# New operation orders for all engines in a fused attention and feed-forward kernel, and 12 more unread products on TensorE

### Which function is being tuned?

```python
# x: (8, 256, 128) float32
x = layernorm(x + dilated_attention(x))   # every second token, 16 heads of 8, softmax over 64 keys
y = x
for l in range(2):                        # two layers, 8 heads of 64, window of 64
    h = shift_token(y)                    # second half of the features from the token before
    q, k, v = split(h @ wqkv[l], 3)
    q, k = rotary_xpos(l2norm(q) * q_scale[l], l2norm(k) * k_scale[l])
    y = y + local_attention(q, k, v) @ wo[l]
    h = layer_norm(shift_token(y), ln_g[l], ln_b[l]) @ w1[l] + b1[l]
    a, g = split(h, 2)
    y = y + (a * gelu(g)) @ w2[l] + b2[l]
return layernorm(x + y)
```

### Which lines change?

On each of TensorE, ScalarE, VectorE and GpSimd the rounds ahead of the loops, together with the first stage, are now one straight list of calls with an order of its own, and so are the rounds behind the loops. The two loops get an order each (`body` and `late`). Waits that stood between the stages are moved into the functions that need them. SyncE's list is as it was. `keep_clock` (a product of a tile of zeros, which nobody reads) gets the bank as an argument and is called for 29 products in place of 17; the 12 more are the last six calls of it below.

```diff
+            def walk(eng, body, late):
             with eng.Fori(FULL, LAST_NORM) as u:
-                body(u, False)
+                body(u)
             with eng.Fori(LAST_NORM, STEPS - 1) as u:
-                body(u, True)
-            for u in range(STEPS - 1, STEPS + 3):
-                body(u, True)
+                late(u)
...
 TensorE, the loop's order:
-                transpose_o(o, 0)
-                transpose_q(p, 0)
-                transpose_k(p, 0)
-                project_o(o, 0)
-                transpose_h2(f)
-                transpose_p(o, 1, 0)
-                scores(p, 0)
-                transpose_p(o, 1, 1)
-                ffn_up(f, 0)
...
+                transpose_q(p, 0)
+                transpose_k(p, 0)
+                transpose_o(o, 0)
+                transpose_p(o, 1, 0)
+                transpose_p(o, 1, 1)
+                project_o(o, 0)
+                scores(p, 0)
+                transpose_h2(f)
+                attend(o, 1)
+                ffn_up(f, 0)
...
 TensorE, the beginning:
-            for b in range(BATCH - 1):
-                a_scores(b + 1)
-                a_transpose(b + 3)
-                a_values(b)
-            a_values(BATCH - 1)
-            pe.wait_ge(s_wlo, 3)
-            pe.wait_ge(s_bf, 5)
-            pe.wait_ge(s_wts, 16 * WTS_DMAS)
-            body(-1, False)
-            body(0, False)
-            shift_of_biases()
...
+            a_scores(7)
+            a_values(6)
+            transpose_h(0)
+            keep_clock(4, bank_s[:, 0, :])
+            project(0, 0, 0)
+            project(0, 0, 1)
+            project(0, 0, 2)
+            keep_clock(1, bank_s[:, 0, :])
+            project(0, 1, 0)
+            keep_clock(2, bank_s[:, 0, :])
+            project(0, 1, 2)
+            project(0, 1, 1)
+            transpose_h(1)
+            keep_clock(3, bank_s[:, 0, :])
+            a_values(7)
+            project(1, 0, 0)
+            project(1, 0, 1)
+            project(1, 0, 2)
+            keep_clock(2, bank_s[:, 0, :])
+            transpose_k(0, 0)
+            transpose_q(0, 0)
+            shift_of_biases()
...
 VectorE, the beginning:
-            dve.wait_ge(s_rot, DEPTH * TILES * 4)
-            body(-1, False)
-            a_shares(1)
-            body(0, False)
-            shift_biases()
-            a_statistics(1)
-            body(1, False)
-            a_normalize(1)
-            walk(dve, body, 2)
...
+            sum_squares(0, 1)
+            a_shares(1)
+            rotate(1, 0, 0)
+            copy_kT(0, 0)
+            copy_qT(0)
+            rotate(1, 0, 1)
+            a_statistics(1)
+            sum_squares(1, 0)
+            row_min(0, 0)
+            a_normalize(1)
+            copy_kT(0, 1)
+            rotate(1, 1, 0)
...
 TensorE, the end:
+            attend(15, 0)
+            transpose_o(15, 0)
+            transpose_p(15, 1, 0)
+            transpose_p(15, 1, 1)
+            project_o(15, 0)
+            transpose_h2(14)
+            attend(15, 1)
+            ffn_up(14, 0)
...
+            ffn_down(14)
+            transpose_h2(15)
+            ffn_up(15, 0)
+            ffn_up(15, 1)
+            ffn_up(15, 2)
+            ffn_down(15)
```

More of the change, by code:

```diff
@@ new lines, in _ @@
+            a_spread(0)
+            a_spread(1)
+            rotary_tables(0)
+            a_spread(2)
+            a_spread(3)
+            rest_of_wqkv(0, 0)
+            rest_of_wqkv(0, 1)
+            a_spread(4)
+            a_spread(5)
+            rotary_tables(1)
+            a_spread(6)
+            a_power(0)
+            a_spread(7)
+            rest_of_wqkv(0, 2)
+            add_rotated(0, 0, 0)
+            add_rotated(0, 0, 1)
+            add_rotated(0, 1, 0)
+            inverse_norms(0, 0)
@@ new lines, in _ @@
+            normalize(0, 0, 0)
+            normalize(0, 0, 1)
+            inverse_norms(0, 1)
+            normalize(0, 1, 0)
+            add_rotated(0, 1, 1)
+            normalize(0, 1, 1)
+            add_rotated(1, 0, 0)
+            add_rotated(1, 0, 1)
+            a_power(1)
+            inverse_norms(1, 0)
+            normalize(1, 0, 0)
+            normalize(1, 0, 1)
+            rest_of_w1(0)
+            rest_of_w1(1)
+            add_rotated(1, 1, 0)
+            add_rotated(1, 1, 1)
@@ new lines, in _ @@
+            rest_of_wqkv(1, 0)
+            inverse_norms(1, 1)
+            add_rotated(2, 0, 0)
+            normalize(1, 1, 0)
+            normalize(1, 1, 1)
+            add_rotated(2, 0, 1)
+            inverse_norms(2, 0)
+            rest_of_wqkv(1, 1)
+            normalize(2, 0, 0)
+            rest_of_wqkv(1, 2)
+            normalize(2, 0, 1)
+            add_rotated(2, 1, 0)
+            add_bias(0)
+            reciprocal_deviation(0)
+            inverse_norms(2, 1)
+            normalize(2, 1, 0)
@@ L594, in a_transpose @@
             def a_transpose(b):
+                if b == 0:
+                    pe.wait_ge(s_const, 16 * CONST_DMAS)
+                for piece, (first, _) in enumerate(A_PIECES):
+                    if b == first:
+                        pe.wait_ge(s_ax[piece], 16)
                 if exists(b - 1):
@@ L692, in project @@
                 bank, done = [(bank_q, s_q_ps), (bank_k, s_k_ps), (bank_v, s_v_ps)][which]
+                if not exists(n - 1):
+                    pe.wait_ge(s_wlo, which + 1)
                 pe.wait_ge(s_hT, n + 1)
@@ L828, in project_o @@
                     pe.wait_ge(x_ready, BATCH + n)
+                if t == 0 and not exists(n - 1):
+                    pe.wait_ge(s_wts, 16 * WTS_DMAS)
                 for j in range(BLOCKS):
@@ new lines, in body, with late @@
+                scores(p, 1)
+                transpose_p(p, 0, 1)
+                project(u, 1, 2)
+                attend(p, 0)
+                transpose_h(u + 1)
+            def late(u):
+                p, o, f = u - 1, u - 2, u - 3
+                transpose_q(p, 0)
+                transpose_k(p, 0)
+                transpose_o(o, 0)
+                transpose_p(o, 1, 0)
+                transpose_p(o, 1, 1)
+                project_o(o, 0)
+                transpose_h2(f)
+                scores(p, 0)
+                ffn_up(f, 0)
+                ffn_up(f, 1)
+                ffn_up(f, 2)
+                project(u, 0, 0)
+                attend(o, 1)
+                transpose_q(p, 1)
+                project(u, 0, 1)
+                transpose_k(p, 1)
+                ffn_down(f)
+                transpose_o(o, 1)
+                project(u, 1, 0)
+                project(u, 0, 2)
+                transpose_p(p, 0, 0)
+                project_o(o, 1)
+                project(u, 1, 1)
+                transpose_p(p, 0, 1)
+                scores(p, 1)
+                project(u, 1, 2)
+                attend(p, 0)
+                transpose_h(u + 1)
@@ new lines, in _ @@
+            keep_clock(5, bank_o)
+            a_transpose(0)
+            keep_clock(4, bank_o)
+            a_transpose(1)
+            a_scores(0)
+            a_transpose(2)
+            keep_clock(8, bank_o)
+            a_scores(1)
+            a_transpose(3)
+            a_values(0)
+            a_scores(2)
+            a_transpose(4)
+            a_values(1)
+            a_scores(3)
+            a_transpose(5)
+            a_values(2)
+            a_scores(4)
+            a_transpose(6)
@@ new lines, in _ @@
+            project(1, 1, 1)
+            transpose_p(0, 0, 1)
+            transpose_p(0, 0, 0)
+            scores(0, 1)
+            transpose_q(1, 0)
+            transpose_k(1, 0)
+            project(2, 0, 1)
+            attend(0, 0)
+            project(2, 0, 0)
+            project(2, 0, 2)
+            transpose_p(0, 1, 0)
+            transpose_p(0, 1, 1)
+            scores(1, 0)
+            transpose_o(0, 0)
+            project(2, 1, 0)
+            project_o(0, 0)
+            project(2, 1, 2)
@@ new lines, in _ @@
+            transpose_k(14, 0)
+            transpose_o(13, 0)
+            transpose_p(13, 1, 0)
+            transpose_p(13, 1, 1)
+            project_o(13, 0)
+            transpose_h2(12)
+            scores(14, 0)
+            ffn_up(12, 0)
+            ffn_up(12, 1)
+            ffn_up(12, 2)
+            project(15, 0, 0)
+            project(15, 0, 1)
+            attend(13, 1)
+            transpose_q(14, 1)
+            project(15, 0, 2)
+            transpose_k(14, 1)
+            project(15, 1, 0)
@@ new lines, in _ @@
+            project(15, 1, 1)
+            ffn_down(12)
+            transpose_o(13, 1)
+            scores(14, 1)
+            transpose_p(14, 0, 0)
+            project_o(13, 1)
+            transpose_p(14, 0, 1)
+            attend(14, 0)
+            transpose_q(15, 0)
+            project(15, 1, 2)
+            transpose_k(15, 0)
+            transpose_o(14, 0)
+            transpose_p(14, 1, 0)
+            transpose_p(14, 1, 1)
+            scores(15, 0)
+            transpose_h2(13)
+            project_o(14, 0)
```

(286 more changed lines are left out.)

494 lines of the change are left out of this document (214 added, 280 removed).

### What did one profiled run look like?

One profiled execution on the slowest core, in us unless ns is written; L12 is line 12 of the kernel. 1 busy time (PEld: TensorE's weight loads), 2 busy tenths in 40 slices (PEclk: granted clock), 3 DMA queues, 4 the chain that ended last, 5 costly groups with the idle time before them and its releaser, 6 DMA issues.

```text
span 434.5 us, 13221 instructions
## 1 busy us (share of the span) xinstructions
PE 380.1 (87%) x4450; PEld 318.6 (73%) x4450; DVE 356.6 (82%) x788; ACT 298.6 (69%) x909; POOL 299.9 (69%) x257
## 2 busy tenths in 40 slices
PE   8859579957899999999999999998989898989844
PEld 6646457636788888888797979797878787878733
DVE  2888647899798989898989898989898989895653
ACT  1755236815788888888888888878777787877611
POOL 5751195797869797887878787968686868784220
PEclk9986855986999999999999999999999999999978
DMA  5622020004121101112121112210202020202000
GB/s 173 223 54 40 2 72 2 25 2 111 45 56 37 54 36 54 61 34 78 33 60 42 48 42 90 73 50 32 72 30 72 30 72 30 63 32 64 20 6 25
DMA packets 25537, 23.29 MB, mean 54 GB/s; under 512 B 9595, under 2 KB 18469, under 8 KB 25509
## 3 DMA queue, kind: packets, MB, share of 16 engines
q1 hardware_dynamic: 25509, 22.93, 17.6%
HBM read 4.92 MB, written 1.05 MB: 14 GB/s over the span
## 4 chain that ended last, share of the span: by engine, by line
PE 46%; DVE 14%; issue 10%; POOL 7%; DMA 2%; SPq 2%; ACT 1%; DVEq 0%; POOLq 0%; ACTq 0%
PE banks L702 9%; PE banks L857 7%; PE banks L806 5%; PE banks L830 5%; PE banks L789 4%; PE banks L870 3%; PE banks L722 3%; PE banks L821 3%; DVE ss L1274 2%; DVE a_xn L1216 2%; PE banks L765 2%; POOL rnorm L519 2%; PE banks L737 2%; DVE rot_s L1260 2%; DVE o_sb L1319 2%
## 5 line engine op out<-in xcount | busy, mean ns | idle before, releaser
L519 POOL TENSOR_TENSOR rnorm<-ssf,minus_half 128x16 f32<-128x16 f32 x32 | 93.4, 2920 | 27.4 <-DVE ssf L1279 27.4
L1015 ACT ACTIVATE probs<-banks,smin 128x128 f32<-128x128 f32 x256 | 90.3, 373 | 9.2 <-DVE smin L1286 9.1
L511 POOL TENSOR_TENSOR qrot<-rot_c,rot_s 128x512 f32<-128x512 f32 x32 | 40.8, 1276 | 48.1 <-DVE rot_s L1260 48.1
L1015 ACT ACTIVATION_READ_ACCUMULATOR probs<-banks,smin 128x1 f32 x256 | 55.0, 215 | 0.0
L1007 ACT ACTIVATE squares<-banks 128x512 f32<-128x512 f32 x64 | 38.5, 601 | 18.8 <-DVE rot_s L1260 17.5
L702 PE MATMUL banks<-wqkv_hi,hT_hi 128*128 128x512 f32 (+1 forms) x96 | 44.6, 465 | 7.2 <-ACT V_next L1038 2.7
L1056 ACT ACTIVATE probsT<-banks 128x512 f32<-128x512 f32 x48 | 28.9, 602 | 28.9 <-PE banks L789 28.9
L1257 DVE TENSOR_TENSOR rot_c<-banks,rot_tab 128x512 f32<-128x512 f32 x64 | 43.9, 685 | 4.2 <-PE banks L702 4.2
L1260 DVE TENSOR_TENSOR rot_s<-banks,rot_tab 128x512 f32<-128x512 f32 x64 | 43.6, 681 | 0.0
L806 PEld LDWEIGHTS banks<-V,probsT 128*64 128x64 f32 x512 | 32.8, 137 | 12.4 <-issue 5.9
L511 POOL TENSOR_TENSOR krot<-rot_c,rot_s 128x512 f32<-128x512 f32 x32 | 41.3, 1290 | 0.0
(11 more groups left out here) (130 smaller groups left out, 1127.1 us busy)
## 6 DMA issues: line engine op xcount, KB each, us to landing
V<-V_next SPq DMA_DIRECT2D x32, 256.0 KB, 2.3
Vmix<-V_next SPq DMA_DIRECT2D x16, 128.0 KB, 2.4
Vmix<-V SPq DMA_DIRECT2D x16, 128.0 KB, 2.4
wqkv_sb<-in_L_ffn_wqkv_dram SPq DMA_DIRECT2D x2, 768.0 KB, 9.3
xs<-X SPq DMA_DIRECT2D x12, 128.0 KB, 2.0
out_dram<-wqkv_sb SPq DMA_DIRECT2D x8, 128.0 KB, 1.9
x_parts<-x_parts SPq DMA_DIRECT2D x16, 56.0 KB, 2.1
X<-in_L_ffn_w_dram SPq DMA_DIRECT2D x2, 341.0 KB, 7.4
```

Of the source, the lines that this page charges most:

```text
L511: nc.gpsimd.tensor_tensor((qrot, krot)[which][t][:, :], rot_c[t][:, which, :], rot_s[t][:, which, :], ALU.add).then_inc((s_qrot, s_krot)[w ...
L519: nc.gpsimd.tensor_tensor(rnorm[t][:, :], ssf[t][:, :], minus_half[:, :], ALU.pow).then_inc(s_rnorm[t], 1)
L1015: last = nc.scalar.activation(probs[t][:, h, :], bank_s[:, half, P * (h % 4):P * (h % 4) + P], ACT.Exp, bias=smin[t][:, h:h + 1], scale=-1 ...
```

### How long did it take before?

| what | value |
|---|---|
| median of 3 runs (lowest to highest) | 437.34 us (436.63 to 437.37) |
| the profiled execution | 436.35 us |
| its span in the trace | 434.5 us |
| PE busy | 380.1 us (87%) |
| PEld busy | 318.6 us (73%) |
| DVE busy | 356.6 us (82%) |
| ACT busy | 298.6 us (69%) |
| POOL busy | 299.9 us (69%) |
| mean granted TensorE clock | 0.939 of full speed |

### What was predicted before the run?

TensorE was taken to set the pace from 130 us on, but not ahead of that. From 437.3 us, 12 (beginning), 3 (loops) and 3 (end) came off: 419 us, 8 times in 10 between 404 and 433.

### Did it help?

New time over old: 0.9531, so faster.

The changed kernel took 416.89 us (median of 4 runs, 415.87 to 417.50) against 437.36 us of the kernel before on the same chip: the ratio is 0.9531, with a 95% interval of 0.9507 to 0.9554. The span of the profiled execution fell from 434.5 to 414.9 us, by 19.6 us. The busy time hardly moved: TensorE 378.9 us (380.1 before), VectorE 350.0 (356.6), ScalarE 299.4 (298.6), GpSimd 299.9 (299.9). What went is idle time.

A forecast was written before the change was run, and what follows sets the result against it.

The forecast's parts named there:

- The beginning: Ahead of the loops: the new order fills two TensorE stretches, 14.3 us at most; counted as 12 us.
- The reason given for that hole: TensorE, 95 to 105 us: late normalization holds VectorE 9.08 us, its transfer 3.24 us, and in-order SyncE starts step 0's shift afterwards.
- The clock: In the beginning's two stretches: half of TensorE's busy time, 2.2 and 3.5 us, comes back if the clock stays up.
- two stretches of 10 us: 55 to 65 and 95 to 105 us: TensorE busy 6.98 and 4.45 us at clock 0.50, to give back its idle time.
- The loops: Looped steps: the order of transposes removes TensorE's 6.6 us wait for o_sb over 13 occurrences; counted as 3 us.
- The end: Behind the loops: steps 14 and 15 interleave with the last feed-forward parts, TensorE busy 7.82 of 19.5 us; counted as 3 us.
- The strongest way to the other side: In 12 looped steps: in-order lists make TensorE wait 1.8 us more each, adding 21.6 us, about 441 us; slower: chance 0.11.

### Why was the prediction right in size and wrong in its main reason?

The prediction was 419 us, with 404 to 433 us as the range; 416.9 us were measured. Its three terms and what they came to:

- The beginning. It counted 12 us, and the first step's feed-forward sum came 14.6 us sooner, 125.3 to 110.7 us. The reading that the gain lies in the beginning, where TensorE was busy for 4.45 of 10 us at half clock, was right.
- The reason given for that hole was wrong in its main step. The prediction took the chain of the profile at its word: the late normalization on VectorE (9.1 us in the chain), the transfer behind it and SyncE's order were to be the cause. With that normalization alone moved to an early place, the old kernel took 436.1 us, only 1.0 us less, although the normalization shrank from 10.7 to 2.7 us and left the chain. A second chain, over GpSimd, was nearly as long and took its place. That the 12 us came near the measured gain is in part luck.
- **The main cause** is the new order of the beginning as a whole: with it alone, in front of the old loops and the old end, the kernel took 425.7 us, 11.5 us less, and by the traces some 3 us more came with the new round behind it. The old order held up two paths of nearly the same length, and both had to become shorter. One ran over VectorE's normalization, which GpSimd's operations beside it slowed, and SyncE; the other ran over GpSimd's list, where five subtractions stood ahead of step 2. With the subtractions alone moved into GpSimd's idle time the old kernel took 429.5 us, 7.6 us less, since this shortened both: the normalization fell from 10.7 to 3.7 us, and GpSimd came through 6.1 us sooner. With the normalization early as well it took 431.0 us; so with the normalization early (436.1 us) the subtractions still cost 5.2 us. Moves that did not feed GpSimd earlier (the bias shift, the statistics of the second group) brought nothing on top of the early subtractions: 430.3 and 430.4 us.
- The rest of the beginning is shown only in part. In the changed kernel the chain no longer runs over GpSimd, and there other places count: the normalization put back to its late place costs 6.8 us (423.7 us), and step 1's projections put back behind step 0's scores cost 9.6 us (426.5 us), since VectorE then waits 7.2 us for them and GpSimd behind it. These prices don't add up. GpSimd's first work on step 0 starts 5.7 us sooner (52.87 and 47.17 us); by the traces TensorE begins with step 0 ahead of the last softmax values (its transposes at 44.95 and 42.55 us), and VectorE does step 0's rotations ahead of the second group's shares, which had taken it from 47.2 to 51.5 us. No run had that alone.
- The clock. The prediction counted the idle time of two stretches of 10 us, 8.6 us, and half of their busy time, 2.2 and 3.5 us, if the clock stays up: 14.3 us at most. Up to step 0's feed-forward sum the busy time, in before and then after (granted clock behind the engines), was

```profile
0.00:125.30 125.30, 97.24 (x1050) 76.14 (x1051) 96.84 (x195) 65.94 (x173) 77.92 (x76) 0.82 0.24 69
```

```profile
0.00:110.70 110.70, 93.60 (x1076) 76.17 (x1077) 88.24 (x195) 65.24 (x172) 78.10 (x76) 0.89 0.27 78
```

  TensorE's idle time fell from 28.1 to 17.1 us, by 11.0 us, and its busy time by 3.6 us. So more idle time went than the two stretches held, and the busy time shrank by less than the 5.7 us counted. The clock stayed up only in part: at its two levels, 1.00 and 0.50, the means are, by estimate, some 45 us at the lower one of 125.3, and some 24 us of 110.7 (the missing share, 0.18 and 0.11, divided by 0.50). The 12 added products were to cost little; without them the kernel took 418.7 us, which the intervals don't tell apart from 416.9.
- The loops. It counted 3 us; the eleven looped steps behind step 0 became 1.6 us faster. TensorE's wait for o_sb, 6.6 us in total between 125 and 400 us of the kernel before, is gone in the changed kernel, where the longest waits of TensorE left between 110 and 385 us are these (total us, times, longest):

```profile
PE banks L879 <- ACT oT L1212: 2.4, 4, 0.6
PE banks L853 <- issue: 0.6, 4, 0.2
```

  But the saved waiting did not come out in full. Over the eleven steps TensorE's busy time, in before and then after, is

```profile
125.30:356.90 231.60, 222.47 (x2707) 191.46 (x2706) 205.73 (x447) 188.41 (x596) 184.04 (x147) 1.00 0.17 52
```

```profile
110.70:340.80 230.10, 225.19 (x2704) 190.50 (x2702) 207.55 (x446) 188.99 (x594) 183.97 (x147) 1.00 0.17 52
```

  Idle time fell from 9.1 to 4.9 us, by 4.2 us, and busy time rose by 2.7 us at nearly the same number of products. The step that failed is the size of this term: half of the listed waiting was counted as time of the kernel, about twice what came out. Why the busy time grew, no run tells.
- The end. It counted 3 us; 3.5 us were measured by the same milestones.
- The strongest way to the other side, in-order lists that make TensorE wait 1.8 us more in each looped step, did not occur in the changed kernel. In the beginning a bad place does cost that way: the 9.6 us of step 1's projections.

### What carries over to other kernels?

When the chain of a profile ends on a late operation, look for the second path that ends beside it before pricing its removal: here the profile named the path over VectorE, and with that path shortened one over GpSimd left only 1.0 us of gain. Idle time up to a common point, at equal work, says how far that point moved, but not which engine moved it; for that take the chain of each variant. In a start-up phase, put deferrable work (here the subtractions for later weights) into the gaps that its engine has anyway; here that alone was worth 7.6 us. A single move may be worth little alone and a lot inside the full change, so test it from both sides: made alone, and undone alone.

### What did the runs show of the hardware?

The same VectorE operation (a tensor_scalar over 128x128 float32, both tensors in SBUF) took 0.33 to 0.35 us or up to 1.66 us, depending on what GpSimd did beside it: 0.34 us in all ten beside an inverse norm of GpSimd (a power over 128x16, 2.90 us, 69.75 to 72.65 us) in the changed kernel, where the last of the ten ended at 72.78 us; 1.06 to 1.66 us in eight of ten beside GpSimd's elementwise sums, products and subtractions in the kernel before, where they ended within 0.1 us of the end of GpSimd's operation (VectorE at 94.60 and 96.18 us begins the next one, GpSimd's subtractions began at 94.56 and 96.13 us). The Trainium skill, in "SBUF — State Buffer", section "Who interferes with whom", says that VectorE shares a port pair with GpSimd and that a tensor_scalar in a 2-port mode and a GpSimd instruction lock each other out, the pair going to whoever issues first for the whole instruction. The traces agree for the elementwise operations of GpSimd (1.06 to 1.66 us against 0.34). They do not agree for the power: ten such VectorE operations started inside one of 2.90 us and took 0.34 us each, and here the measurement decides. In the kernel before this contention was worth 7 us of VectorE (10.7 us against 3.7 us with the subtractions moved away, at the same place in VectorE's list); what it cost the kernel by itself, no run shows.
